# Relative-position attention on one core: queries loaded once into six half-unit buffers, a group's keys in one load of 128 rows, and an output projection that begins part by part

## The diff under test

Queries: u_queries and s_queries, with two halves each, become three pairs of half-unit buffers which both products read. A half is asked for when the content product of the unit that used the buffer has finished with it. Keys: their DRAM layout grows from 24 to 32 rows a head, the 8 spare rows are stored as zeros in the phase before (one store a batch), and a group's keys come in one load of 128 rows where there were four of 24 rows. The zeroing of the keys' buffers is gone. The table that places the eight rounds of the unshifted product in the steps of a unit is shifted by one round. Projection: each of the four parts of the loads has its own semaphore, and TensorE and GpSimd wait for the part that they need. The batch number is kept as a round and a turn.

```diff
@@ the phase that stores queries, keys and values
-        zeros = ph.sb("zeros", [HEADS * (SLOT - PARTS - 2), S])
+        zeros = ph.sb("zeros", [HEADS * (SLOT - PARTS), S])
...
+                for b in range(B):
+                    sp.dma_start(spare_key_rows(scratch["k"], b), zeros[:]).then_inc(stored, 16)
...
+def spare_key_rows(dram, b):
+
+    return bass.AP(tensor=dram.tensor, offset=b * (HEADS * SLOT * S) + PARTS * S,
+                   ap=[[SLOT * S, HEADS], [S, SLOT - PARTS], [1, S]])
+
+
+def group_keys(dram, b, g):
+
+    return bass.AP(tensor=dram.tensor, offset=b * (HEADS * SLOT * S) + g * (P * S), ap=[[S, P], [1, S]])
@@ the attention
-    AHEAD = [(0,), (1, 2), (3,), (4,), (5,), (6, 7), (), ()]
+    AHEAD = [(0, 1), (2,), (3,), (4,), (5, 6), (7,), (), ()]
...
+        def buffer_uses(self, g):
+            return self.round * HEAD_GROUPS + (self.turn * HEAD_GROUPS + g) // TURNS
...
-        u_queries = [ph.sb(f"u_queries{k}", [P, RUN // 2 * P], F32R) for k in range(2)]
-        s_queries = [ph.sb(f"s_queries{k}", [P, RUN // 2 * P], F32R) for k in range(2)]
+        queries = [[ph.sb(f"queries{i}_{k}", [P, RUN // 2 * P], F32R) for k in range(2)] for i in range(TURNS)]
...
                 def load_keys(b, g):
-                    for h in range(GROUP):
-                        sp.dma_start(keys[g % 2][h * SLOT:h * SLOT + PARTS, :].bitcast(F32),
-                                     head_keys(scratch["k"], b.n, g * GROUP + h)).then_inc(keys_loaded[g % 2], 16)
+                    sp.dma_start(keys[g % 2][:].bitcast(F32), group_keys(scratch["k"], b.n, g))\
+                        .then_inc(keys_loaded[g % 2], 16)
...
                 def unit(b, g):
                     N = b.unit(g)
                     first = b.known() and N == 0
-                    if unit_after(b, g, 2):
-                        wait_apart(sp, u_ready, UNIT * (N + 2), passed)
-                        load_queries(u_queries, u_queries_loaded, *unit_after(b, g, 2), 1)
                     if not first:
                         wait_apart(sp, s_ready, RUN * N, passed)
-                    load_queries(s_queries, s_queries_loaded, b, g, 1)
+                    if unit_after(b, g, 2):
+                        load_queries(*unit_after(b, g, 2), 1)
+                        move_behind(*unit_after(b, g, 2))
                     if unit_after(b, g, 1):
                         load_keys(*unit_after(b, g, 1))
-                    if unit_after(b, g, 2):
-                        move_behind(*unit_after(b, g, 2))
-                    if unit_after(b, g, 1):
                         if not first:
                             wait_apart(sp, pv_ready, TILES * N, passed)
                         load_values(*unit_after(b, g, 1))
                     if unit_after(b, g, 2):
                         move_wrapped(*unit_after(b, g, 2))
-                    if unit_after(b, g, 1):
+                    if unit_after(b, g, 3):
                         wait_apart(sp, s_ready, RUN * N + RUN // 2, passed)
-                        load_queries(s_queries, s_queries_loaded, *unit_after(b, g, 1), 0)
-                    if unit_after(b, g, 3):
-                        wait_apart(sp, u_ready, UNIT * (N + 2) + UNIT // 2, passed)
-                        load_queries(u_queries, u_queries_loaded, *unit_after(b, g, 3), 0)
+                        load_queries(*unit_after(b, g, 3), 0)
...
-                for queries in u_queries + s_queries:
-                    pool.memset(queries[:].bitcast(F32), 0.0).then_inc(zeros_set, 1)
-                for i in range(2):
-                    pool.memset(keys[i][:].bitcast(F32), 0.0).then_inc(zeros_set, 1)
+                for half in all_queries:
+                    pool.memset(half[:].bitcast(F32), 0.0).then_inc(zeros_set, 1)
@@ the output projection
                     sp.dma_start(x[:, b * S:(b + 4) * S].rearrange("p (b e) -> p b e", b=4),
-                                 x_by_rows(scratch["o"], b, 4)).then_inc(o_loaded, 16)
+                                 x_by_rows(scratch["o"], b, 4)).then_inc(o_loaded[b // 4], 16)
                     sp.dma_start(x_saved[:, b * S:(b + 4) * S].rearrange("p (b e) -> p b e", b=4),
-                                 x_by_rows(scratch["x"], b, 4)).then_inc(x_loaded, 16)
+                                 x_by_rows(scratch["x"], b, 4)).then_inc(x_loaded[b // 4], 16)
...
+                    if b % 4 == 0:
+                        pe.wait_ge(o_loaded[b // 4], 16)
...
-                pe.wait_ge(o_loaded, 16 * 4)
...
-                pool.wait_ge(x_loaded, 16 * 4)
-                with pool.Fori(0, B) as b:
-                    pool.tensor_tensor(rows_at(x_saved, b), rows_at(x_saved, b), bo[:], ALU.add).then_inc(bias_done, 1)
+                for k in range(4):
+                    pool.wait_ge(x_loaded[k], 16)
+                    with pool.Fori(4 * k, 4 * k + 4) as b:
+                        pool.tensor_tensor(rows_at(x_saved, b), rows_at(x_saved, b), bo[:], ALU.add)\
+                            .then_inc(bias_done, 1)
```

More of the change, by code:

```diff
@@ L1577, in _ @@
                         .then_inc(stored, 16)
-                sp.dma_start(pos_out(scratch, PARTS + 2, SLOT - PARTS - 2), zeros[:]).then_inc(stored, 16)
+                sp.dma_start(pos_out(scratch, PARTS + 2, SLOT - PARTS - 2), zeros[0:HEADS * (SLOT - PARTS - 2), :])\
+                    .then_inc(stored, 16)
+                for b in range(B):
+                    sp.dma_start(spare_key_rows(scratch["k"], b), zeros[:]).then_inc(stored, 16)
                 with sp.Fori(0, B // 2) as i:
@@ L1584, in _ @@
                         for slot, part in ((0, 0), (1, 1), (2, 0)):
-                            sp.dma_start(parts_out(scratch["q"], b, slot), q_parts[par][:, part, :].bitcast(F32))\
+                            sp.dma_start(parts_out(scratch["q"], b, slot, PARTS), q_parts[par][:, part, :].bitcast(F32))\
                                 .then_inc(stored_qk[par], 16)
                         for slot, part in ((0, 0), (1, 0), (2, 1)):
-                            sp.dma_start(parts_out(scratch["k"], b, slot), k_parts[par][:, part, :].bitcast(F32))\
+                            sp.dma_start(parts_out(scratch["k"], b, slot, SLOT), k_parts[par][:, part, :].bitcast(F32))\
                                 .then_inc(stored_qk[par], 16)
@@ L1591, in _ @@
                             .then_inc(stored_qk[par], 16)
-                sp.wait_ge(stored, 16 * (B + 6))
+                sp.wait_ge(stored, 16 * (2 * B + 6))
                 for par in range(2):
@@ L1711, in pos_rows, with parts_out @@
     return bass.AP(tensor=scratch["pos"].tensor, offset=0, ap=[[S, P], [P * S, HEAD_GROUPS], [1, S]])
[L1714 to L1722, removed]
+def parts_out(dram, b, slot, rows):
+    return bass.AP(tensor=dram.tensor, offset=b * (HEADS * rows * S) + slot * (HD * S),
+                   ap=[[rows * S, HEADS], [S, HD], [1, S]])
+def spare_key_rows(dram, b):
[3 more added lines that the diff above has]
+    return bass.AP(tensor=dram.tensor, offset=b * (HEADS * SLOT * S) + g * (P * S), ap=[[S, P], [1, S]])
 def head_queries(dram, b, h, half):
@@ L1758, in relative_attention_phase, with n @@
     BEHIND_MOVES = 16 * 2
-    QUERY_LOADS = KEY_LOADS = 16 * GROUP
+    QUERY_LOADS = 16 * GROUP
     @dataclass(frozen=True)
     class Batch:
-        n: object
+        round: object
         turn: int
+        @property
+        def n(self):
+            return self.round * TURNS + self.turn
         def moved(self, by):
-            return Batch(self.n + by, (self.turn + by) % TURNS)
+            return Batch(self.round + (self.turn + by) // TURNS, (self.turn + by) % TURNS)
         def unit(self, g):
@@ L1773, in buffer @@
             return (self.turn * HEAD_GROUPS + g) % TURNS
+        def buffer_uses(self, g):
+            return self.round * HEAD_GROUPS + (self.turn * HEAD_GROUPS + g) // TURNS
         def known(self):
-            return isinstance(self.n, int)
+            return isinstance(self.round, int)
     def batch(n):
-        return Batch(n, n % TURNS)
+        return Batch(n // TURNS, n % TURNS)
     def over_turns(eng, body):
@@ L1785, in over_turns @@
             for k in range(TURNS):
-                body(Batch(i * TURNS + (1 + k), (1 + k) % TURNS))
+                body(Batch(i + (1 + k) // TURNS, (1 + k) % TURNS))
         for n in range(B - TURNS, B):
@@ L1816, in relative_attention_phase @@
         back_ps = ph.ps("back", [P, S])
-        u_queries = [ph.sb(f"u_queries{k}", [P, RUN // 2 * P], F32R) for k in range(2)]
-        s_queries = [ph.sb(f"s_queries{k}", [P, RUN // 2 * P], F32R) for k in range(2)]
+        queries = [[ph.sb(f"queries{i}_{k}", [P, RUN // 2 * P], F32R) for k in range(2)] for i in range(TURNS)]
+        all_queries = [half for unit_queries in queries for half in unit_queries]
         keys = [ph.sb(f"keys{i}", [P, S], F32R) for i in range(2)]
@@ L1835, in relative_attention_phase @@
         pos_loaded = ph.sem("pos_loaded")
```

(50 more changed lines are left out.)

## The program it belongs to

```python
        q = heads(x @ Wq + bq)
        k = heads(x @ Wk + bk)
        val = heads(x @ Wv + bv)
        pos = _sinusoid_pos_emb(S, D) @ Wp + bp
        pos = pos.reshape(S, H, P).transpose(1, 0, 2)
        content_score = jnp.einsum('bhsp,bhtp->bhst', q + u, k)
        pos_score = jnp.einsum('bhsp,htp->bhst', q + v, pos)
        pos_score = _relative_shift(pos_score)
        score = (content_score + pos_score) / jnp.sqrt(jnp.float32(P))
        weights = jax.nn.softmax(score, axis=-1)
        out = jnp.einsum('bhst,bhtp->bhsp', weights, val)
        out = out.transpose(0, 2, 1, 3).reshape(B, S, D)
        return out @ Wo + bo
```

## Where the time went without the edit

| what | value |
|---|---|
| time, median of 3 runs | 3804.97 us (3802.04 to 3813.12) |
| the profiled execution: its own time, its span | 3816.07 us, 3814.3 us |
| busy: TensorE matmul, VectorE, ScalarE, GpSimd | 82%, 72%, 59%, 55% of the span |
| granted TensorE clock, mean of the span | 0.892 |
| DMA moved in the span | 604.65 MB, mean 159 GB/s |

### One profiled run, no edit

The page is one execution under the profiler, slowest core; times in us unless marked ns, Lnnn a source line. Parts: engine busy times, 40 slices in busy tenths (PEclk is TensorE's granted clock), DMA queues, the critical chain, the costliest instruction groups (busy, mean ns, idle before and its releaser), DMA issues. The chain is left out here.

```text
span 3814.3 us, 78416 instructions
## 1 busy us (share of the span) xinstructions
PE 3116.4 (82%) x22900; PEld 2541.1 (67%) x22900; DVE 2742.1 (72%) x8031; ACT 2240.0 (59%) x3242; POOL 2092.3 (55%) x2926
## 2 busy tenths in 40 slices
PE   7996779948999254988989889888898887479994
PEld 6883368846888132767777777777677776467883
DVE  7887978867777472777777677677677776477774
ACT  3433334425777123777777777777787775156773
POOL 2222111157466315767777777777777764475664
PEclk9996689958999685999999999999999999679997
DMA  9102000012477685778888878887788875213776
GB/s 383 83 0 102 0 12 0 0 44 70 145 247 235 186 276 152 192 188 199 199 198 202 195 190 202 191 193 187 190 204 199 195 191 131 100 45 101 246 245 223
DMA packets 574892, 604.65 MB, mean 159 GB/s; under 512 B 379361, under 2 KB 422385, under 8 KB 571058
## 3 DMA queue, kind: packets, MB, share of 16 engines
q0 software_dynamic: 313088, 307.66, 31.8%
q1 hardware_dynamic: 261426, 292.45, 25.6%
HBM read 186.82 MB, written 124.78 MB: 82 GB/s over the span
## 5 line engine op out<-in xcount | busy, mean ns | idle before, releaser
L1988 POOL DMA_DIRECT2D rel_score<-rel_padded x1376 | 845.0, 623 | 343.7 <-PE rel_o L2045 158.7
L2094 ACT COPY rel_padded<-rel_u 128x1024 f32<-128x1024 f32 x512 | 518.8, 1013 | 353.1 <-PE rel_u L2006 342.2
L2006 PE MATMUL rel_u<-rel_pos,rel_u_queries 128*128 128x512 f32 x1024 | 464.0, 476 | 198.3 <-ACT rel_padded L2094 125.1
L2152 DVE CUSTOM_DVE_ANT_0 rel_score<-rel_s,rel_score 128x512 f32<-128x512 f32 x688 | 470.4, 685 | 164.7 <-PE rel_s L2020 106.5
L2158 DVE COPY rel_score<-rel_tps 128x512 f32<-128x512 f32 x602 | 414.4, 689 | 207.9 <-PE rel_tps L2030 206.7
L2020 PE MATMUL rel_s<-rel_keys,rel_s_queries 128*128 128x512 f32 x1024 | 510.2, 519 | 52.9 <-DMA rel_s_queries<-q_scratch 24.1
L2100 ACT ACTIVATE rel_score<-rel_score,rel_neg_max 128x512 f32<-128x512 f32 x688 | 498.6, 725 | 85.3 <-DVE rel_neg_max L2152 59.1
L2006 PEld LDWEIGHTS rel_u<-rel_pos,rel_u_queries 128*128 128x128 f32 x1024 | 326.2, 332 | 271.1 <-ACT rel_padded L2094 178.8
L1988 POOL DMA_DIRECT2D all_x<-rel_padded x672 | 412.6, 623 | 151.9 <-PE rel_o L2045 72.1
L2020 PEld LDWEIGHTS rel_s<-rel_keys,rel_s_queries 128*128 128x128 f32 x1024 | 319.5, 323 | 150.2 <-DVE rel_neg_max L2152 95.6
L2030 PE MATMUL rel_tps<-all_ident,rel_score 128*128 128x128 f32 x2752 | 379.0, 283 | 7.4 <-ACT rel_score L2100 5.5
(11 more groups left out here) (365 smaller groups left out, 6656.5 us busy)
## 6 DMA issues: line engine op xcount, KB each, us to landing
rel_score<-rel_padded POOLq DMA_DIRECT2D x1376, 128.0 KB, 4.7
all_x<-rel_padded POOLq DMA_DIRECT2D x672, 128.0 KB, 4.7
moe1a_w<-w_rows_scratch SPq DMA_DIRECT2D x78, 512.0 KB, 4.7
moe1b_w<-w_rows_scratch SPq DMA_DIRECT2D x78, 512.0 KB
expert_rows_scratch<-moe0a_zeros SPq DMA_DIRECT2D x24, 1397.5 KB, 35.8
rel_padded<-rel_padded SPq DMA_DIRECT2D x64, 224.0 KB, 6.3
q_scratch<-qkv_q_parts SPq DMA_DIRECT2D x48, 256.0 KB, 2.9
k_scratch<-qkv_k_parts SPq DMA_DIRECT2D x48, 256.0 KB, 3.4
```

Source lines behind the costliest of these rows:

```text
L1988: pool.dma_start(run_of(b.buffer(g), piece), shifted_run_of(g % 2, piece))\
L2006: last = pe.matmul(u_ps[:, c * S:(c + 1) * S], u_queries[z // 4][:, row::RUN // 2], pos[:, g, :], start=True, stop=True)
L2094: act.copy(padded[g % 2][:, 2 * z:2 * z + 2, 1:PAD_W], u_ps[:].rearrange("p (r e) -> p r e", r=2)).then_inc(u_copied, 1)
L2152: dve.tensor_tensor_reduce(rows, s_ps[c][:], rows, 1.0, 3.0e38, ALU.add, ALU.min, accum_out=neg_max[:, s % 4 * 2 + c:s % 4 * 2 + c + 1])\
```

## A guess before measuring

The prediction took TensorE as the attention's fullest engine (267 of 300 us), its idle time partly caused by query loads. It summed 60 + 20 + 15 - 11 - 2 = 82 us less: 3723 us, range 3665 to 3775 us.

## On the chip

Run time went down by 1.6%.

The changed kernel took 3751.45 us (median of 4 runs, 3750.2 to 3753.26) against 3809.05 us for the kernel before (4 runs, 3802.04 to 3826.73). The ratio is 0.9842, with a 95% interval of 0.9807 to 0.9877: 58 us less, and far less scatter. The profiled execution's span fell from 3814.3 to 3748.4 us, by 65.9 us.

A forecast was written before the change was run, and what follows sets the result against it.

The forecast's parts named there:

- Load waits, 60 us: In the relative attention, nearly all of TensorE's 60 us of waits for u_queries (35.9) and s_queries (24.1) is gained.
- 20 us for clock and aftermath: In the attention, 20 us more gained from TensorE's granted clock and from what follows each load hole.
- Projection, 15 us: In the projection, loads in parts let three quarters of GpSimd's 16 adds (19.7 us) run under them: about 15 us gained.
- Zeros, 11 us: In the projections' phase before, 16 stores of zeros, 4.2 MB, take 16 us at its rate; 11 us counted as lost.
- setting up, 2 us: At the start, more buffers to set and more loads ahead of the first unit add about 2 us.

The follow-up runs named there:

- queries' part alone: The kernel before with only the three pairs of half-unit query buffers and their request order; keys in four loads, old table, old projection, no spare zeros: 3737.14 us, ratio 0.9819.
- everything twice: The changed kernel with every query load issued a second time to DRAM and the keys in four loads of 32 rows: 4005.4 us, ratio 1.0532.

## Looking back

### Why the prediction was right in sign and too large

The forecast was 3723 us, 82 us less; the measured time is 3751 us, 58 us less (ratio 0.9842, 0.9807 to 0.9877). The direction and the range held; the gain is 1.6%, clear of noise, where 2.2% was forecast.

**The main cause.** The kernel got faster because SyncE, which issues every load and small move of the attention in order, was short of time, and the change cut its query and key loads from 20 to 9 a unit. Two runs show it with the query buffers and the order of requests of before. With half of the query loads left out, 12 issues for 20, the kernel took 3732.4 us against 3800.1 us. With the keys alone in one load, 17 issues for 20, it took 3752.0 us, though it moved more bytes, and TensorE's waits for queries between 1700 and 3000 us fell from 42.2 to 11.6 us. With the query bytes and packets of before put back by two more issues a unit, the changed kernel stayed at 3754.2 us. SyncE waited for other engines 44 us of 1300 before and 471 us after. A queue that hardly ever waits for anybody else is late, and each of its loads comes late by whatever stands ahead of it. The Trainium skill places the wait there too ("DMA: Bandwidth & Descriptors", Anatomy of one DMA — SWDGE (gpsimd) path: the DMA engines do not wait on semaphores, any wait happens on the issuing sequencer before dispatch); the trace agrees, with 162.2 us of SyncE's waits for its own moves, behind which the query loads stood.

What was short is SyncE's time, not the number of issues. From the traces, the middle 48 units of each kernel (us a unit, but for the last two columns: TensorE's waits for loads in all 48 units, and the attention from its first to its last content matmul):

```
                               issues  their  wait for   wait for   TensorE's   attention
                                       time   own moves  engines    load waits
before                          24.2   18.5     3.4        1.0        42.2        1731
keys in one load                21.2   16.1     1.5        4.4        11.3        1659
half of the query loads         16.2   13.0     0.5        9.1         0.0        1654
queries' part alone             16.2   17.8     0.0        4.9         1.7        1653
the change                      13.3   13.3     0.4        9.5         0.0        1670
the change, old table           13.3   13.7     0.0        9.3         0.0        1653
the change, one more issue
  for each half's second copy   15.3   15.7     1.3        6.2         0.3        1672
the change, everything twice    24.3   23.8     0.1        1.9       140.2        1912
```

The queries' part alone saved only 0.7 us of issuing a unit. It also put the keys' loads between SyncE's own moves and its wait for them, and that wait, 3.4 us a unit, is gone; how its gain divides between fewer issues, this order and the earlier requests, no run shows. The gains don't add either: with 17 issues most of it is there, and from 12 to 9 the attention gains nothing more (1652.6 and 1653.3 us with the old table). So the keys' load, with its 7 us of zeros, did not pay beside the queries' part. The queries' part with the new projection, and neither the keys' load nor the new table, was not run; 3737.1 us less some 15 is an estimate of 3722 us for it.

**Load waits, 60 us, and 20 us for clock and aftermath.** The forecast took the waits of TensorE for queries as gained, and a third of it again for the lower clock around each hole. The waits went to zero. The attention fell by 61 us with the change, but by 78 us (1731.1 to 1653.3 us) when the old table of rounds was kept, so this estimate of 80 us was right in size for the part of the change that it spoke of; that it is so close is luck, since the execution of before that was profiled lay 7 us over its median. Its reason was only half right: it counted both the fewer issues and the longer lead of six buffers, and the runs show that fewer issues with the old lead suffice. The row that it read for the clock, 0.69 from 2250 to 2260 us, shows no load hole: TensorE's idle time there was at a restart of the attention's loop, which the change leaves as it was.

```profile
2252.43 0.63 PE L2020 MATMUL rel_s<-rel_keys,rel_s_queries 128*128 128x512 f32 x1 [2.80 <-issue]
...
2255.75 1.94 PE L2030 MATMUL rel_tps<-all_ident,rel_score 128*128 128x128 f32 x8 [1.93 <-issue]
```

The clock does fall behind load waits elsewhere. After one of 3.90 us, ended at 2404.87 us, TensorE was busy for the whole of the next stretch, at the lower level:

```profile
2405.00:2410.00 5.00, 5.00 (x40) 3.88 (x44) 2.80 (x8) 2.36 (x3) 0.00 (x0) 0.50 0.69 182
```

How much of the gain is the clock's is not shown: the faster version of the attention has the lower mean clock, 0.96 against 0.99.

**The step that failed: the table had no term.** The change also moved the rounds of the unshifted product from (0), (1,2), (3), (4), (5), (6,7) to (0,1), (2), (3), (4), (5,6), (7), and the sum left this out as if it were free. It cost 16.6 us: with the old table put back alone the changed kernel took 3736.7 us, and the attention 1653.3 us where it was 1669.9. The new table gives units of 25.75 us, nearly all alike; the old one gives units of 24.9 and 26.4 us, which are shorter in the mean. The rhythm looks better and is slower. Why it is slower stays open.

**Projection, 15 us.** The forecast had three quarters of GpSimd's adds run under the loads, and that is what happened. Each group of four adds starts within 0.4 us of the landing of its part (3193.93, 3199.87 and 3205.29 us for the first three), while the DMA engines are full; only the last four come behind the loads:

```profile
3194.28 4.95 POOL L2257 TENSOR_TENSOR proj_x_saved<-proj_x_saved,proj_bo 128x512 f32 x4 [51.09 <-DMA proj_x_saved<-x_scratch]
3200.11 4.97 POOL L2257 TENSOR_TENSOR proj_x_saved<-proj_x_saved,proj_bo 128x512 f32 x4 [0.88 <-DMA proj_x_saved<-x_scratch]
3205.52 4.97 POOL L2257 TENSOR_TENSOR proj_x_saved<-proj_x_saved,proj_bo 128x512 f32 x4 [0.45 <-DMA proj_x_saved<-x_scratch]
3210.89 4.96 POOL L2257 TENSOR_TENSOR proj_x_saved<-proj_x_saved,proj_bo 128x512 f32 x4 [0.40 <-DMA proj_x_saved<-x_scratch]
```

```profile
3204.00:3208.00 4.00, 4.00 (x38) 3.93 (x37) 2.07 (x3) 1.77 (x4) 3.55 (x4) 1.00 1.05 387
3208.00:3212.00 4.00, 4.00 (x38) 4.00 (x38) 2.07 (x3) 1.72 (x3) 3.60 (x4) 1.00 0.27 99
```

From the first load's issue to the end of the last add it is 31.9 us, where it was 46.7: 14.8 us less. Taken at TensorE, the gap between the last transpose of the attention and the first of the projection fell by 16.6 us, from 30.5 to 13.9, and 1.0 us of it was lost again before the next phase's first transpose.

**Zeros, 11 us, and setting up, 2 us.** Measured 7.1 and 3.3 us. The zeros went out between 1320 and 1331 us, where the DMA engines had room before (a share of 0.26, and 0.96 after), so less than half of their 16 us at the phase's rate remained.

The terms as measured: 78 of attention less 17 for the table, 17 of projection, less 7 and 3, and less 1.5 of small differences, is 66 us, which is the difference of the two profiled spans (3814.3 and 3748.4 us). The medians differ by 58 us, because the kernel before scatters, from 3790.7 to 3825.6 us over the runs beside the experiments, and the profiled one was among its slower.

### What to carry to other kernels

Look at the waits of the engine that issues the DMAs before those of the engine that computes: if it hardly ever waits for another engine, its time is a resource, and merging or dropping a few of its issues can be worth more than their bytes; here three of 20 brought 48 us net, and twice the query bytes by two more issues cost 3 us, which is within the noise. Once that engine has slack, further issues saved bring nothing. When a change touches a schedule table beside its main part, time the table by itself. Units that are all alike are no sign of a good schedule: the mean is what counts. And before a low clock is put down to a wait, look at what the idle time just before it was.

### What the runs showed of the hardware

An issue from SyncE isn't a fixed price. In the kernel before, one query load of 24 KB held its queue for 0.30 us at the least and 2.34 us at the most, with the same shape and size. The mean of all of SyncE's DMA issues in the attention doesn't go by their number. With the buffers and the order of before it is 0.76 to 0.80 us, at 24.2, 21.2 and 16.2 issues a unit. With the six buffers and their order it is 0.98 to 1.09 us, at 13.3 to 24.3 issues a unit (counts and durations of the issues in the traces, over 48 units). What they wait for inside was not tried.

A restart of the attention's loop costs some 8 us. The loop takes three batches, twelve units, and where the other units are even, two in twelve stand out: 30.7 and 29.4 us among units of 25.75 us with the change. At one of them the waits view of the changed kernel, 1900 to 1960 us, has:

```profile
PE rel_s L2019 <- issue: 4.3, 1, 4.3
PE rel_tps L2029 <- issue: 1.8, 1, 1.8
```

"issue" is time in which the engine waited for nothing that the profile shows. The kernel before has such holes too, of 3.2, 2.8 and 2.6 us near 1927, 2250 and 2579 us, twelve units apart. The Trainium skill ("Runtime: NRT & Kernel Launch", Instruction fetch mechanics) says that a taken branch to a target outside the fetched window stalls the engine until it has been fetched. The trace agrees in place and in period, 12 units; that the fetch is the cause was not tried. With three restarts, and 7.9, 8.6 and 7.9 us over two units at them (the second is 30.7 + 29.4 - 2 x 25.75), it is some 24 us of the changed kernel.
